# Token attention: ScalarE's full-precision copy of a projection behind the set's exponentials

## Chip, cores and metric

One core of one Trainium2 chip. The metric is the device time of one execution in microseconds (us). Engines: PE is TensorE, PEld its weight loads, ACT is ScalarE, DVE is VectorE, POOL is GpSimd, SP is SyncE.

## What is computed

The reference takes an image batch x (2, 128, 48, 48). It adds a convolutional neighbourhood attention, then treats the 48x48 positions as 2304 tokens of 128 channels, adds an attention over all tokens (8 heads of 48, a relative-position bias), and adds a gated expert layer (8 experts, the best 2). The change lies in the token attention alone:

```python
q = shape(hidden_states @ wq)
k = shape(hidden_states @ wk)
v = shape(hidden_states @ wv)
scores = jnp.einsum('bhqd,bhkd->bhqk', q, k)
scores = scores + compute_bias(rel_bias, S, S)
attn = jax.nn.softmax(scores.astype(jnp.float32), axis=-1).astype(scores.dtype)
out = jnp.einsum('bhqk,bhkd->bhqd', attn, v)
out = out.transpose(0, 2, 1, 3).reshape(B, S, N_HEADS * D_KV)
return out @ wo
```

Full precision is kept by splitting each factor into a rounded part and the remainder (hi and lo), so a product is three matmuls, or two where parts are stacked.

## The kernel before

The token attention (function `attention_stage`) works on 16 heads: 2 images by 8 heads. Its order is written out by hand. Each engine has its own block with a function `step(n, m, m_next, a)`, in which head n is scored and weighed while head m = n + 1 is projected. The first step (n is None) only projects head 0. The 15 steps n = 0 to 14 do both, step 15 only scores, and the last one finishes. Most steps lie in two hardware loops of two steps for each turn (function `run`, three turns and two turns), the rest is written out.

A step has 30 sets, numbered 0 to 29, five for each of the six query chunks of 384 tokens (`BAND`). `j` is the set's place in its chunk. A set holds two key pairs (a pair is two tiles of 128 keys), or one where j is 4. For a set TensorE computes the scores into `a_s` (four banks of PSUM, two for each pair; L1406 and L1411), VectorE adds the position bias near the diagonal (L1567), and ScalarE takes the exponentials into `a_p` (`exponentials`, L1530). TensorE weighs the values with them one set later (L1421, into `a_o`). Between these stand the row maxima of a later head or chunk: TensorE L1395 into `a_m`, VectorE L1594 and L1598 into `a_tm`.

Twelve sets of a step carry one projection of head m each: 15, 16, 18, 19, 20, 21, 23, 24, 25, 26, 28 and 29 (`PROJ_SET`). Sets 17, 22 and 27 carry the output product of the chunk before (L1429) in its place. All of them write one bank of PSUM, `misc`, named `a_x` in the trace. In a projection set:

- TensorE multiplies (L1388, three matmuls into `a_x`) and counts `proj`, then goes on with the set's scores, a row maximum and the weighing of the set before.
- ScalarE waits for `proj` and writes the rounded copy (L1510 into `a_k_hl` with a bias, or L1513 into `a_q_hh`). It then waits until GpSimd has split the projection before (`proj_lo`), and copies `a_x` in full precision into the one buffer `a_pf` (L1516), which counts `proj_kept`.
- GpSimd waits for `proj_kept` and subtracts the rounded copy from `a_pf` (L1344 for a key chunk, L1349 for a query chunk), which counts `proj_lo`.

Who waits for the full-precision copy: GpSimd's split, and TensorE, whose next use of `a_x` stands behind a wait for `proj_kept` (`take` in its `step`). That next use is the next set's projection or output product, and it stands ahead of the next set's scores in TensorE's queue. At the head's end, set 0 of the next step waits for all twelve splits:

```python
if i == 0:
    pe.wait_ge(s["proj_lo"], 2 * BANDS * n + 2 * BANDS)
score(n, a, SETS[i])
```

In sets with j = 0 ScalarE also empties `a_o` of the chunk before, behind the exponentials (`keep_out`, L1504 into `a_of`).

Of the kernel before, what the change touches and what calls it, by code (L numbers as in the profile page):

```python
# [1043 lines left out]
PROJ_SET = [15, 16, 18, 19, 20, 21, 23, 24, 25, 26, 28, 29]  # L1044
# [7 lines left out]
def far_side(kt, chunk):  # L1052

    return 0 if kt - CT * chunk <= 1 else 1


def near_cols(kt, chunk):

    d = (kt - CT * chunk) * TILE
    a, b = (0, d + TILE + REACH) if far_side(kt, chunk) == 0 else (d - REACH, BAND)  # L1060
    a, b = max(a, 0), min(b, BAND)
    return (a, b) if a < b else None
# [73 lines left out]
def attention_stage(env, x_hi, x_lo, tok, v_store, bias_store, max_store, w_head, w_o, w_f, loaded, expert_w):  # L1136
# [5 lines left out]
    with ExitStack() as ctx:  # L1142
# [28 lines left out]
        def misc_cols():  # L1171
            return misc[:, 0, 0:BAND]

        def chunk(c):
            return slice(c * BAND, (c + 1) * BAND)
# [12 lines left out]
        def run(eng, step):  # L1188


            step(None, 0, 1, 1)
            step(0, 1, 2, 0)
            for img, last in ((0, H1 - 2), (1, N - 4)):
                with eng.Fori(img * H1 // 2, last // 2) as it:
                    n = Head(eng, it * 2 + 1, img)
                    step(n, n + 1, n + 2, 1)
                    step(n + 1, n + 2, n + 3, 0)
                if img == 0:
                    step(H1 - 1, H1, H1 + 1, 1)
                    step(H1, H1 + 1, H1 + 2, 0)  # L1200
            step(N - 3, N - 2, N - 1, 1)
            step(N - 2, N - 1, None, 0)
            step(N - 1, None, None, 1)
            step(N, None, None, 0)

        def weighs(n):

            return n is not None and not (isinstance(n, int) and n == N)

        def left_over(n):  # L1210

            return n is not None and not (isinstance(n, int) and n == 0)

        def chunk_before(n, c):

            return (n, c - 1) if c else (n - 1, BANDS - 1)

        def has_before(n, c):
            return left_over(n) if c == 0 else weighs(n)

        def sets(n):

            return range(len(SETS) if not (isinstance(n, int) and n == N) else OUT + 1)
# [11 lines left out]
        def ring(a, g):  # L1235
            return (g + a * SLOTS) % P_RING

        def half(n):

            return n // 2 if isinstance(n, int) else n.number() // 2  # L1240
# [251 lines left out]
        @block.scalar  # L1492
        def _(act):
            act.sem_inc(s["exp"], 2)

            def split_qk(m):
                act.wait_ge(s["qk_in"], 16 * m + 16)
                act.activation(qk_hi[:, :], qk_f[:, :], ACT.Copy).then_inc(s["qk_hi"], 1)

            def keep_out(n, c):  # L1500
                act.wait_ge(s["weighted"], SLOTS * n + PAIRS * (c + 1))
                if c or not isinstance(n, int) or n:
                    act.wait_ge(s["z"], BANDS * n + c)
                act.activation(o_f[:, :], o_ps[:, 0, 0:BAND], ACT.Copy).then_inc(s["kept"], 1)  # L1504

            def project(m, b, i):
                which, c = PROJ[i]
                act.wait_ge(s["proj"], 2 * BANDS * m + i + 1)
                if which:
                    act.activation(k_hl[b][:, chunk(c)], misc_cols(), ACT.Identity,  # L1510
                                   bias=cst[:, C_ONE:C_ONE + 1]).then_inc(s["proj_hi"], 1)
                else:
                    act.activation(q_hh[b][:, chunk(c)], misc_cols(), ACT.Copy).then_inc(s["proj_hi"], 1)  # L1513
                if i or not isinstance(m, int) or m:
                    act.wait_ge(s["proj_lo"], 2 * BANDS * m + i)
                act.activation(proj_f[:, :], misc_cols(), ACT.Copy).then_inc(s["proj_kept"], 1)  # L1516

            def exponentials(n, a, g):
                c, j = divmod(g, PAIRS)
                sides = [far_side(kt, c) for kt in KEY_PAIRS[c][j]]  # L1520
                near = [near_cols(kt, c) for kt in KEY_PAIRS[c][j]]
                each = ((0, 2),) if sides[0] == sides[1] else ((0, 1), (1, 2))
                for first, last in each:
                    if any(near[first:last]):
                        kt = [KEY_PAIRS[c][j][k] for k in range(first, last) if near[k]][-1]
                        act.wait_ge(s["near"], len(NEAR) * n + NEAR.index((c, kt)) + 1)
                    else:
                        act.wait_ge(s["scores"], SLOTS * n + g + 1)
                    col = SUN - 1 if sides[first] == 0 else 0
                    ins = act.activation(probs[:, 2 * ring(a, g) + first:2 * ring(a, g) + last, :],  # L1530
                                         s_ps[:, 2 * (g % 2) + first:2 * (g % 2) + last, 0:BAND], ACT.Exp,
                                         bias=bias_s[a][:, col:col + 1])
                ins.then_inc(s["exp"], 1)

            def step(n, m, m_next, a):
                b = 1 - a
                if n is None:
                    split_qk(m)
                for i in sets(n):
                    c, j = divmod(i, SPC)  # L1540
                    if m is not None and i in PROJ_SET:
                        project(m, b, PROJ_SET.index(i))
                    if weighs(n):
                        if i == 0:
                            act.wait_ge(bs_in[a], 16 * (half(n) + 1))
                        for g in SETS[i]:
                            exponentials(n, a, g)
                    if j == KEEP and has_before(n, c):
                        keep_out(*chunk_before(n, c))
                    if n is not None and m is not None and i == QK_SET:  # L1550
                        split_qk(m)

            run(act, step)

        @block.vector
# [497 lines left out]
```

## Time and profile before

| what | value |
|---|---|
| median of 3 runs | 2985.46 us (2984.9 to 2990.46) |
| profiled execution | 2988.21 us |
| its span, first to last instruction | 2986.4 us |
| PE busy | 2727.9 us (91%) |
| DVE busy | 1875.3 us (63%) |
| ACT busy | 1492.9 us (50%) |
| POOL busy | 482.4 us (16%) |
| first projection of the token attention starts | 597.4 us |
| its last output product starts | 2428.1 us |

Busy time counts an engine's instructions with overlaps joined. The 1.8 us between the span and the execution's own time lie ahead of the first instruction and behind the last. Times in rows are us from the span's start; a row of the timeline is a start, a duration, the engine, the line, the operation, output and inputs, and in brackets how long the engine sat idle before and what released it.

### The profile page before, as it was taken

The page shows a single profiled execution, that of the slowest core. Times are in us where ns is not written, and L with a number is a line of the kernel's source. Part 1 is how long each engine was busy: PE and PEld are TensorE (multiplying, and loading weights), DVE is VectorE, ACT ScalarE, POOL GpSimd, SP SyncE. Part 2 cuts the span into 40 slices and gives each one's busy share as a digit, 9 for nine tenths or more (in the row PEclk, how much of TensorE's full clock was granted, in tenths as well). Part 3 has the DMA queues.
Part 4 walks back from the last instruction along what each step waited for, and adds up shares of the span by engine and source line. Part 5 has one row for each costly group of instructions (what it writes and reads, how often), then busy time and mean ns, then how long its engine had stood idle before and what let it go on. Part 6 is the DMA issues. An engine that isn't in the chain of part 4 may idle for free. (4 is left out here: it accounts for less than half of the span.)

```text
span 2986.4 us, 49601 instructions
## 1 busy us (share of the span) xinstructions
PE 2727.9 (91%) x15596; PEld 1757.2 (59%) x15596; DVE 1875.3 (63%) x3389; ACT 1492.9 (50%) x2373; POOL 482.4 (16%) x594
## 2 busy tenths in 40 slices
PE   5887878679999999999999999899999986999999
PEld 5767768435555455455555555455555465888887
DVE  4444351446666666666666666566666646788887
ACT  2262351435455455455455555455455444555555
POOL 1001001312112112112112112012112002121122
PEclk9988889769999999999999999999999976999999
DMA  3341330520000000000000000000000000000000
GB/s 122 87 63 36 75 49 9 163 85 3 12 14 3 13 14 3 13 14 3 12 13 3 12 14 3 13 14 3 12 12 1 1 1 1 4 7 4 7 4 8
DMA packets 111408, 69.26 MB, mean 23 GB/s; under 512 B 79896, under 2 KB 105048, under 8 KB 110208
## 3 DMA queue, kind: packets, MB, share of 16 engines
q1 hardware_dynamic: 108608, 55.30, 8.0%
q0 software_dynamic: 2304, 10.77, 2.3%
q8 instruction: 123, 2.02, 0.5%
q14 instruction: 85, 0.70, 0.2%
q10 hardware_dynamic: 288, 0.48, 0.0%
HBM read 45.16 MB, written 22.10 MB: 23 GB/s over the span
## 5 line engine op out<-in xcount | busy, mean ns | idle before, releaser
L1530 ACT ACTIVATE a_p<-a_s,a_bias_s 128x768 f32<-128x768 f32 (+1 forms) x912 | 743.6, 864 | 684.6 <-DVE a_s L1567 625.2
L1598 DVE TENSOR_REDUCE a_tm<-a_m 128x6 f32<-128x768 f32 x864 | 827.3, 958 | 205.8 <-PE a_m L1395 189.0
L1421 PE MATMUL a_o<-a_p,a_v 128*64 128x384 f32 x3456 | 664.9, 501 | 0.0
L1406 PE MATMUL a_s<-a_q_hh,a_k_hl 128*128 128x384 f32 x1728 | 432.4, 362 | 25.1 <-ACT a_p L1530 20.5
L1395 PE MATMUL a_m<-a_k_hl,a_q_hh 64*128 64x384 f32 x1728 | 350.1, 401 | 51.5 <-DVE a_tm L1598 27.3
L1406 PEld LDWEIGHTS a_s<-a_q_hh,a_k_hl 128*128 128x128 f32 x1728 | 286.2, 189 | 118.4 <-ACT a_p L1530 95.5
L1421 PEld LDWEIGHTS a_o<-a_p,a_v 128*64 128x64 f32 x3456 | 205.8, 136 | 251.5 <-issue 248.2
L1395 PEld LDWEIGHTS a_m<-a_k_hl,a_q_hh 64*128 64x128 f32 x1728 | 164.5, 186 | 319.8 <-DVE a_tm L1598 292.9
L1567 DVE SCALAR_TENSOR_TENSOR a_s<-a_bias_s,a_s 128x155 f32<-128x155 f32 (+2 forms) x448 | 161.3, 363 | 230.7 <-PE a_s L1411 228.5
L1411 PE MATMUL a_s<-a_q_lm,a_k_hl 64*128 64x384 f32 x1728 | 281.5, 395 | 0.0
L1369 POOL TENSOR_TENSOR tok<-tok,a_ho 128x384 f32<-128x384 f32 x96 | 96.2, 1002 | 900.6 <-DVE a_ho L1619 900.6
L1594 DVE TENSOR_TENSOR a_m<-a_m,a_bias_m 128x128 f32<-128x128 f32 (+2 forms) x640 | 130.5, 245 | 168.2 <-PE a_m L1395 164.9
L1854 ACT ACTIVATE e_wf<-e_h_ps 128x512 f32<-128x512 f32 x216 | 129.2, 598 | 194.7 <-PE e_h_ps L1816 194.7
L1894 DVE SCALAR_TENSOR_TENSOR e_wf<-e_g_ps,e_b,e_wf 128x512 f32<-128x512 f32 x216 | 162.2, 751 | 97.9 <-ACT e_wf L1854 62.3
L1411 PEld LDWEIGHTS a_s<-a_q_lm,a_k_hl 64*128 64x128 f32 x1728 | 133.0, 185 | 121.6 <-issue 121.6
L1902 DVE TENSOR_TENSOR e_alo<-e_wf,e_ahi 128x512 fp32r<-128x512 f32 x216 | 189.2, 876 | 0.0
L1344 POOL TENSOR_TENSOR a_k_hl<-a_pf,a_k_hl 64x256 fp32r<-64x256 f32 x192 | 112.9, 588 | 370.6 <-ACT a_pf L1516 363.1
L1941 POOL TENSOR_TENSOR t<-t,e_wf 128x512 f32 (+1 forms) x72 | 93.7, 1301 | 404.3 <-DVE e_wf L1910 404.3
L1349 POOL TENSOR_TENSOR a_q_lm<-a_pf,a_q_hh 128x384 fp32r<-128x384 f32 x96 | 96.2, 1002 | 258.7 <-ACT a_pf L1516 258.7
L1861 ACT ACTIVATE e_ahi<-e_wf 128x512 fp32r<-128x512 f32 x216 | 134.4, 622 | 0.5 <-DVE e_wf L1894 0.5
L1388 PE MATMUL a_x<-x_hi,a_qkhi 128*128 128x384 f32 x192 | 87.8, 457 | 19.7 <-DVE a_qklo L1624 15.7
L1510 ACT ACTIVATE a_k_hl<-a_x,cst 128x384 fp32r<-128x384 f32 x96 | 56.1, 585 | 99.3 <-PE a_x L1388 99.3
(235 smaller groups left out, 3920.3 us busy)
## 6 DMA issues: line engine op xcount, KB each, us to landing
n_k<-qk_store SPq DMA_DIRECT2D x36, 192.0 KB, 6.1
n_q<-qk_store POOLq DMA_DIRECT2D x36, 192.0 KB, 9.0
v_store<-v_sb SPq DMA_DIRECT2D x6, 1152.0 KB, 5.1
a_v<-v_store SPq DMA_DIRECT2D x16, 432.0 KB, 3.9
e_wf<-w SPq DMA_DIRECT2D x3, 1536.0 KB, 10.6
a_q_lm<-max_store SPq DMA_DIRECT2D x192, 1.5 KB
t<-x SPq DMA_DIRECT2D x2, 1152.0 KB, 7.6
qk_store<-c_k_hi SPq DMA_DIRECT2D x12, 192.0 KB, 1.9
```

Of the source, the lines that this page charges most:

```text
L1395: mm = pe.matmul(m_ps[:, k, 0:BAND], q_hh[b][rows(k), tile(qt)], every_other(k_hl[b], k, group), start=True, stop=True)
L1406: pe.matmul(s_ps[:, 2 * (g % 2) + k, 0:BAND], k_hl[a][:, tile(KEY_PAIRS[c][j][k])], q_hh[a][:, chunk(c)], start=True, stop=False)
L1411: mm = pe.matmul(s_ps[:, 2 * (g % 2) + k, 0:BAND], k_hl[a][rows(k), tile(KEY_PAIRS[c][j][k])], q_lm[a][rows(k), chunk(c)], start=False, st ...
L1421: mm = pe.matmul(o_ps[k * HALF:(k + 1) * HALF, 0, 0:BAND], vh[a][:, KEY_PAIRS[c][j][k], :], probs[:, 2 * ring(a, g) + k, :], start=(j == 0 ...
L1530: ins = act.activation(probs[:, 2 * ring(a, g) + first:2 * ring(a, g) + last, :], s_ps[:, 2 * (g % 2) + first:2 * (g % 2) + last, 0:BAND], ...
L1567: dve.scalar_tensor_tensor(sc, bias_s[a][:, u0:u0 + near[1] - near[0]], bias_s[a][:, side:side + 1], sc, ALU.subtract, ALU.add).then_inc(s ...
L1594: dve.tensor_tensor(sc, sc, bias_m[b][:, tab:tab + width], ALU.add).then_inc(s["max_near"], 1)
L1598: dve.tensor_reduce(to, m_ps[:, :, 0:BAND].rearrange("p b (t x) -> p b t x", x=TILE), AX.X, ALU.max).then_inc(s["max_read"], 1)
L1854: act.activation(silu[:, i % 2, :], h_ps[:, i % 2, 0:WIDE], ACT.Silu).then_inc(s["silu"], 1)
L1861: act.activation(a_hi[:, i % A_RING, :], a_f[:, i % A_RING, :], ACT.Copy).then_inc(s["hi"], 1)
L1894: dve.scalar_tensor_tensor(a_f[:, i % A_RING, :], g_ps[:, i % 2, 0:WIDE], b3_sb[:, i:i + 1], silu[:, i % 2, :], ALU.add, ALU.mult).then_in ...
L1902: dve.tensor_tensor(a_lo[:, i % LO_RING, :], a_f[:, i % A_RING, :], a_hi[:, i % A_RING, :].bitcast(F32), ALU.subtract).then_inc(s["lo"], 1)
```

## The change

In ScalarE's block the full-precision copy leaves `project` and becomes a function of its own, `keep_proj`, called behind the set's exponentials and ahead of `keep_out`. The waits and counts of each instruction stay as they are.

```diff
                 else:
                     act.activation(q_hh[b][:, chunk(c)], misc_cols(), ACT.Copy).then_inc(s["proj_hi"], 1)
+
+            def keep_proj(m, i):
+
                 if i or not isinstance(m, int) or m:
                     act.wait_ge(s["proj_lo"], 2 * BANDS * m + i)
                 act.activation(proj_f[:, :], misc_cols(), ACT.Copy).then_inc(s["proj_kept"], 1)
@@ -1545,6 +1548,8 @@
                         for g in SETS[i]:
                             exponentials(n, a, g)
+                    if m is not None and i in PROJ_SET:
+                        keep_proj(m, PROJ_SET.index(i))
                     if j == KEEP and has_before(n, c):
                         keep_out(*chunk_before(n, c))
```

ScalarE's queue of the kernel before, in a step, at sets 15 and 16. `a_pf` is the full-precision copy, `a_k_hl` the rounded one, `a_p` the exponentials; the waits are semaphores:

```order
L1510 ACTIVATE a_k_hl<-a_x,cst 128x384 [waits a_s_proj]
L1516 ACTIVATE a_pf<-a_x 128x384 [waits a_s_proj_lo]
L1530 ACTIVATE a_p<-a_s,a_bias_s 128x768 [waits a_s_near]
L1530 ACTIVATE a_p<-a_s,a_bias_s 128x768 [waits a_s_scores]
L1504 ACTIVATE a_of<-a_o 128x384 [waits a_s_z,a_s_weighted]
L1510 ACTIVATE a_k_hl<-a_x,cst 128x384 [waits a_s_proj]
L1516 ACTIVATE a_pf<-a_x 128x384 [waits a_s_proj_lo]
```

The copy stands second in the set, ahead of both exponentials.

The same place in the changed kernel (L1519 is the copy, L1533 the exponentials):

```order
L1510 ACTIVATE a_k_hl<-a_x,cst 128x384 [waits a_s_proj]
L1533 ACTIVATE a_p<-a_s,a_bias_s 128x768 [waits a_s_near]
L1533 ACTIVATE a_p<-a_s,a_bias_s 128x768 [waits a_s_scores]
L1519 ACTIVATE a_pf<-a_x 128x384 [waits a_s_proj_lo]
L1504 ACTIVATE a_of<-a_o 128x384 [waits a_s_z,a_s_weighted]
L1510 ACTIVATE a_k_hl<-a_x,cst 128x384 [waits a_s_proj]
```

The copy has moved past two exponentials, and the emptying of `a_o` now stands behind it.

TensorE's queue in both kernels, from the end of set 25's scores to the first scores of set 26 (L1411 is the scores' second part, L1395 a row maximum, L1421 the weighing, L1388 the projection):

```order
L1411 MATMUL a_s<-a_q_lm,a_k_hl 128x384 x4
L1395 MATMUL a_m<-a_k_hl,a_q_hh 128x384 [waits a_s_max_read]
L1395 MATMUL a_m<-a_k_hl,a_q_hh 128x384
L1421 MATMUL a_o<-a_p,a_v 64x384 [waits a_s_exp]
L1421 MATMUL a_o<-a_p,a_v 64x384
L1388 MATMUL a_x<-x_hi,a_qkhi 128x384 [waits a_s_proj_kept]
L1388 MATMUL a_x<-x_hi,a_qklo 128x384
L1388 MATMUL a_x<-x_lo,a_qkhi 128x384
L1406 MATMUL a_s<-a_q_hh,a_k_hl 128x384 [waits a_s_exp]
```

Nothing moves on TensorE: set 26's projection waits for `proj_kept`, which set 25's copy counts, and the scores of set 26 stand behind it.

## Rows read from the trace of the kernel before

**Rows 1.** Busy time by stretch (stretch, length, busy PE, PEld, DVE, ACT, POOL, clock, DMA).
```profile
713.00:2320.00 1607.00, 1552.94 (x8803) 838.37 (x8801) 1073.74 (x2115) 860.00 (x1273) 278.98 (x351) 1.00 0.06 9
```
**Rows 2.** Waits of PE from 713 to 2322 us: total us, times, longest.
```profile
PE a_s L1406 <- ACT a_p L1530: 14.8, 54, 0.7
PE a_m L1395 <- DVE a_tm L1598: 13.1, 34, 0.6
PE a_m L1395 <- issue: 10.1, 4, 3.4
```
**Rows 3.** Tile a_pf: all its copies, then the timeline of head 0's first ones.
```profile
L1516 ACT ACTIVATE a_pf<-a_x x192: 481/485/513, 599.2 to 2321.3; 128x384 f32<-128x384 f32 x192
...
599.25 0.48 ACT L1516 ACTIVATE a_pf<-a_x 128x384 f32<-128x384 f32 x1
599.78 0.69 PE L1388 MATMUL a_x<-x_hi,a_qkhi 128*128 128x384 f32 x1 [1.05 <-ACT a_pf L1516]
```
**Rows 4.** Timeline of sets 20 and 21 of one step.
```profile
1280.66 0.86 PE L1406 MATMUL a_s<-a_q_hh,a_k_hl 128*128 128x384 f32 x4
1282.22 1.70 ACT L1530 ACTIVATE a_p<-a_s,a_bias_s 128x768 f32<-128x768 f32 x2 [0.40 <-DVE a_s L1567]
1282.97 0.44 PE L1388 MATMUL a_x<-x_hi,a_qkhi 128*128 128x384 f32 x1
1283.61 0.98 PE L1406 MATMUL a_s<-a_q_hh,a_k_hl 128*128 128x384 f32 x4
1283.81 0.49 ACT L1504 ACTIVATE a_of<-a_o 128x384 f32<-128x384 f32 x1
```
**Rows 5.** Timeline, sets 16, 26, 23, 28: exponentials, and the next writer of a_x.
```profile
1266.32 1.69 ACT L1530 ACTIVATE a_p<-a_s,a_bias_s 128x768 f32<-128x768 f32 x2 [0.28 <-DVE a_s L1567]
1267.95 0.94 PE L1429 MATMUL a_x<-a_wof,a_of 128*128 128x130 f32 x6
...
1304.11 1.69 ACT L1530 ACTIVATE a_p<-a_s,a_bias_s 128x768 f32<-128x768 f32 x2 [0.37 <-DVE a_s L1567]
1305.86 0.94 PE L1429 MATMUL a_x<-a_wof,a_of 128*128 128x130 f32 x6
...
1293.65 1.69 ACT L1530 ACTIVATE a_p<-a_s,a_bias_s 128x768 f32<-128x768 f32 x2 [0.54 <-DVE a_s L1567]
1295.28 0.44 PE L1388 MATMUL a_x<-x_hi,a_qkhi 128*128 128x384 f32 x1
...
1311.87 1.84 ACT L1530 ACTIVATE a_p<-a_s,a_bias_s 128x384 f32<-128x384 f32 x3 [0.21 <-PE a_s L1411]
1313.92 0.44 PE L1388 MATMUL a_x<-x_hi,a_qkhi 128*128 128x384 f32 x1
```
**Rows 6.** Timeline, set 24 and its next projection, then set 29 and the next step's scores.
```profile
1297.12 0.90 ACT L1530 ACTIVATE a_p<-a_s,a_bias_s 128x768 f32<-128x768 f32 x1
1298.72 0.44 PE L1388 MATMUL a_x<-x_hi,a_qkhi 128*128 128x384 f32 x1
...
1315.50 0.91 ACT L1530 ACTIVATE a_p<-a_s,a_bias_s 128x768 f32<-128x768 f32 x1
1315.70 1.00 POOL L1349 TENSOR_TENSOR a_q_lm<-a_pf,a_q_hh 128x384 fp32r<-128x384 f32 x1 [2.96 <-ACT a_pf L1516]
1317.36 0.96 PE L1406 MATMUL a_s<-a_q_hh,a_k_hl 128*128 128x384 f32 x4
```
**Rows 7.** Two loop edges: PE's idle time, and the stretches that follow (columns as rows 1).
```profile
980.84 0.44 PE L1395 MATMUL a_m<-a_k_hl,a_q_hh 64*128 64x384 f32 x2 [2.00 <-issue]
981.00:985.00 4.00, 3.42 (x18) 1.65 (x18) 3.15 (x7) 1.57 (x2) 0.00 (x0) 1.00 0.03 8
...
1205.36 0.44 PE L1395 MATMUL a_m<-a_k_hl,a_q_hh 64*128 64x384 f32 x2 [2.60 <-issue]
1206.00:1209.00 3.00, 3.00 (x12) 1.74 (x13) 2.19 (x5) 0.36 (x1) 0.00 (x0) 0.51 0.00 0
```

## Prediction

> **What bounds the kernel now.** I read the stretch first. In the 1607 us of token attention in which a head is scored while the next is projected, TensorE is busy for 1552.94 us, 97%, at a granted clock of 1.00, its upper level of 2.4 GHz; VectorE is busy for 1073.74 us and ScalarE for 860.00 us, 67% and 54% [rows 1]. So what holds TensorE back here is added to the time. Then the waits of TensorE in that stretch: 14.8 us for exponentials, 13.1 us for the reading of row maxima, and 10.1 us at loop edges, 38 us in all [rows 2]. None of it is a wait for the full-precision copy. That wait exists in the program and shows only where nothing lies beside the copies: in head 0's projections TensorE sits idle until the copy is done [rows 3]. The question is whether the moved copy makes this wait show in the other heads.
>
> **What the change moves.** It adds and removes no work. 192 copies [rows 3] are 12 for each of 16 heads. The 12 of head 0 have no exponentials beside them and stay where they are in time. The other 180 stand in 15 steps and move past the exponentials of their set. On ScalarE they pass two, three or one ACTIVATE; on TensorE, VectorE, GpSimd and SyncE no row moves, and no DMA moves.
>
> **What ScalarE gains: nothing.** The exponentials might start earlier without the copy ahead of them. But in the two-pair sets ScalarE sat idle for 0.21 to 0.54 us before them until VectorE's bias addition or the scores were done [rows 4, 5], and in the one-pair sets they follow the scores closely. Their start is set by TensorE's scores. I take 0.
>
> **What TensorE loses: the next use of the bank a_x.** I work out when it can start. Work behind exponentials on ScalarE starts 0.11 us before their end, as a_of does (1283.81 against 1282.22 + 1.70 = 1283.92) [rows 4]. The copy takes 0.485 us in the median, and TensorE starts 0.05 us behind it (599.25 + 0.48 to 599.78) [rows 3]. So the next writer of a_x can start 0.43 us after the exponentials end, and the pause is that time less the start it has now.
>
> - **Sets 15, 20, 25** (j = 0). Set 20's exponentials end at 1283.92, so set 21's projection starts at 1284.35 and not at 1282.97 [rows 4]: a pause of 1.38 us. The set is short on TensorE, since only one pair is weighed in it. Three of them: 4.14 us a head.
> - **Sets 16, 21, 26** (j = 1, output product next). Set 16: 1266.32 + 1.69 + 0.43 = 1268.44 against 1267.95, 0.49 us; set 26: 1304.11 + 1.69 + 0.43 = 1306.23 against 1305.86, 0.37 us [rows 5]. Something comes off. TensorE's four score matmuls took 0.98 us in set 21 and 0.86 us in set 20 [rows 4], because set 21 waited for set 20's second exponential; behind the new pause that one is done. That returns 0.12 us: 0.37 and 0.25 us. With set 21 like set 26, 0.87 us a head.
> - **Sets 18, 23, 28** (j = 3). Set 23: 1293.65 + 1.69 + 0.43 = 1295.77 against 1295.28, 0.49 us. Set 28: 1311.87 + 1.84 + 0.43 = 1314.14 against 1313.92, 0.22 us [rows 5]. For set 18 I take the middle, 0.35 us. Together 1.06 us.
> - **Sets 19 and 24** (one pair, a projection next). Set 24: 1297.12 + 0.90 + 0.43 = 1298.45, ahead of 1298.72 [rows 6]. No pause.
> - **Set 29** (one pair, the next step's scores wait for GpSimd). The copy would end at 1315.50 + 0.91 - 0.11 + 0.49 = 1316.79; the split takes 1.00 us, and with a handover of 0.05 us on either side the scores start at 1317.89 and not at 1317.36 [rows 6]: 0.53 us. Three of the 15 step ends are loop edges (two in the loop of three turns, one in that of two), where TensorE idles for 2 us or more anyway [rows 2, 7]; there it costs nothing.
>
> What is queued behind the pausing instruction is the set's scores, hence its bias additions and exponentials, hence the next copy: each set moves as a whole, and the pauses add up. Behind the copy on ScalarE, the emptying of a_o moves later by some 0.4 us, which nobody meets, since the weighing that needs it stands behind the next set's scores on TensorE. GpSimd's splits start later, but it is busy for 279 us of 1607 [rows 1].
>
> **The sum.** 4.14 + 0.87 + 1.06 = 6.07 us a head, by 15 heads 91.1 us. Twelve step ends by 0.53 us are 6.4 us. Together **97.5 us slower**. The rows are from an execution of 2988.21 us, 0.1% above the median of 2985.46; on the median the sum gives **3083 us**.
>
> Bounds for what the rows do not show. Below: all of TensorE's waits for exponentials and row maxima, 27.9 us [rows 2], could be slack that swallows pauses; then 97.5 - 27.9 = 69.6 us, 3055 us. Above: if the 0.12 us does not come back (45 times, 5.4 us) and the loop edges pay too (1.6 us), 3090 us, and for each fall of the clock some 1.5 us more. I take the sum itself, since those waits come at other places of the queue than the pauses.
>
> TensorE's clock needs a look, as the pauses come 45 times at 1.38 us. At one loop edge TensorE idled for 2.60 us and the granted clock was 0.51 afterwards, its lower level; at another it idled for 2.00 us and the clock stayed at 1.00 [rows 7]. 1.38 us is below both, so I charge nothing. The Trainium skill speaks against the change here: the page "TensorE: Matmul & The Clock Gate", section "A second HAM failure mode: psum-queue depth-cycling", tells of a kernel whose TensorE idled briefly and often between groups of matmuls, so that the clock swung between its two levels. By that rule the sum would be the one of the third rival below; the idle 2.00 us at a clock of 1.00 speaks against it.
>
> **Rivals.**
>
> 1. *The pauses are partly swallowed.* TensorE waits at other places vanish as VectorE and ScalarE get time to catch up. For it: 27.9 us of such waits [rows 2]. Against it: they are short (0.7 us at most) and TensorE is busy for 97%. It gives about 3055 us.
> 2. *Faster.* The copy did hold the exponentials, TensorE's 14.8 us of waits for them [rows 2] go, and the copy is still done in time: 2985.5 - 14.8 = 2971 us. It decides if exponentials could start so early that they end 0.43 us before the next use of a_x, in set 20 by 1282.54 and not 1283.92. Against it: they wait for scores that TensorE itself makes [rows 4, 5].
> 3. *The clock falls.* Each long pause brings a stretch at the lower level. 3 us at 0.51 [rows 7] lose about 1.5 us of work: 45 by 1.5 is 68 us more, 3151 us.
> 4. *Nothing to measure.* TensorE does not really wait for the copy where the queue says so, and the time stays within 0.2% of 2985.5 us (6 us, about what a measurement here can tell from no change). Against it: the wait shows in head 0 [rows 3].
>
> **How the numbers follow.** The forecast has a chance of 0.82, rival 1 0.08, rival 3 0.06, rival 2 0.02 and rival 4 0.02. The predicted time is 3083 us. The range reaches from 3050, just below rival 1, to 3108, which is 3090 and a dozen falls of the clock; it leaves out rivals 2 to 4. Faster by over 0.2%: 0.02. Within: 0.02. Slower: 0.82 + 0.08 + 0.06 = 0.96.
>
> **What would show it.** In the changed kernel's waits, TensorE's line 1388 waits for a_pf for about 4.1 + 1.06 us a head, 78 us, and line 1429 for some 13 us, where before neither showed. From the start of set 20's exponentials to set 21's projection it should be 2.13 us, where it is 0.75 us now (1282.22 to 1282.97) [rows 4]. Scores at step ends wait for GpSimd's a_q_lm for some 0.5 us. Busy times stay as they are, and the granted clock stays 1.00 in that stretch. The forecast is wrong if these waits appear and the time does not follow (other waits shrank: rival 1), if the copy is done before the bank is wanted (rivals 2 and 4), or if the clock falls below 1.00 behind the pauses (rival 3).

## The result, and the profile after

The changed kernel takes **3083.43 us** in the median of 4 runs (3078.3 to 3085.78), the kernel before 2985.18 us beside it. The ratio is 1.0324, with a 95% interval of 1.0305 to 1.0342: slower by 98 us, where 97.5 us were forecast. The spans of the two profiled executions differ by 95.9 us (3082.3 less 2986.4).

First the busy time of the changed kernel from 713 to 2420 us, in the columns of [rows 1], then TensorE's waits in the same stretch (total us, times, longest).

```profile
713.00:2420.00 1707.00, 1559.74 (x8840) 843.83 (x8836) 1080.88 (x2120) 871.28 (x1279) 281.69 (x353) 1.00 0.06 9
```

```profile
PE a_x L1388 <- ACT a_pf L1519: 70.7, 89, 1.3
PE a_x L1429 <- ACT a_pf L1519: 17.4, 44, 0.5
PE a_s L1406 <- ACT a_p L1533: 15.0, 50, 0.8
PE a_m L1395 <- DVE a_tm L1603: 13.2, 35, 0.6
PE a_m L1395 <- issue: 9.4, 4, 2.8
PE a_s L1406 <- POOL a_q_lm L1349: 7.0, 11, 0.8
```

TensorE is as busy as in [rows 1], in a stretch that is 100 us longer (the two stretches hold about the same work, 8840 matmuls against 8803), and the granted clock is 1.00 as before (it falls at loop edges alone, at two of them in the kernel before and at all three here). From set 15's projection of the first step to the last output product both kernels run the same 8928 matmuls, and TensorE is busy for 1575 us in both. The first two waits and the last are new against [rows 2]; they make 95.1 us. The three in the middle were there before, at the same size.

Now sets 15 and 16 of one step of the changed kernel, in the timeline; they answer to [rows 4, 5].

```profile
1296.85 1.69 ACT L1533 ACTIVATE a_p<-a_s,a_bias_s 128x768 f32<-128x768 f32 x2 [0.78 <-DVE a_s L1572]
...
1298.43 0.49 ACT L1519 ACTIVATE a_pf<-a_x 128x384 f32<-128x384 f32 x1
...
1298.98 0.44 PE L1388 MATMUL a_x<-x_hi,a_qkhi 128*128 128x384 f32 x1 [1.31 <-ACT a_pf L1519]
...
1299.60 0.86 PE L1406 MATMUL a_s<-a_q_hh,a_k_hl 128*128 128x384 f32 x4
...
1301.31 1.70 ACT L1533 ACTIVATE a_p<-a_s,a_bias_s 128x768 f32<-128x768 f32 x2 [0.92 <-DVE a_s L1572]
...
1302.89 0.49 ACT L1519 ACTIVATE a_pf<-a_x 128x384 f32<-128x384 f32 x1
...
1303.53 0.93 PE L1429 MATMUL a_x<-a_wof,a_of 128*128 128x130 f32 x6 [0.52 <-ACT a_pf L1519]
```

The exponentials end at 1298.54 and the projection of set 16 starts at 1298.98, 0.44 us later, after an idle 1.31 us. ScalarE now sits idle for longer ahead of its exponentials (0.78 and 0.92 us, against 0.40 and 0.28 us [rows 4, 5]): it was not the engine that gained, as they start 2.20 us behind the projection of set 15 in both kernels. The score matmuls of set 16 take 0.86 us and no longer 0.98.

### The profile page after: what moved, and what is told of

Read it like the earlier page. It is cut to its first block and busy times, and to the rows that moved or that the text cites. A ratio compares the mean times of both kernels' runs of the same rounds, so it can differ in the third digit from the quotient of the medians.

```text
span 3082.3 us, 49601 instructions
## 1 busy us (share of the span) xinstructions
PE 2728.8 (89%) x15596; PEld 1760.5 (57%) x15596; DVE 1878.6 (61%) x3389; ACT 1501.6 (49%) x2373; POOL 484.1 (16%) x594
## 5 line engine op out<-in xcount | busy, mean ns | idle before, releaser
L1533 ACT ACTIVATE a_p<-a_s,a_bias_s 128x768 f32<-128x768 f32 (+1 forms) x912 | 744.0, 865 | 767.6 <-DVE a_s L1572 701.9
L1421 PE MATMUL a_o<-a_p,a_v 128*64 128x384 f32 x3456 | 665.8, 502 | 0.0
L1395 PE MATMUL a_m<-a_k_hl,a_q_hh 64*128 64x384 f32 x1728 | 347.3, 398 | 49.4 <-DVE a_tm L1603 27.4
L1421 PEld LDWEIGHTS a_o<-a_p,a_v 128*64 128x64 f32 x3456 | 205.9, 136 | 252.7 <-issue 249.4
L1395 PEld LDWEIGHTS a_m<-a_k_hl,a_q_hh 64*128 64x128 f32 x1728 | 164.2, 186 | 311.0 <-DVE a_tm L1603 285.7
L1411 PE MATMUL a_s<-a_q_lm,a_k_hl 64*128 64x384 f32 x1728 | 281.3, 394 | 0.0
L1411 PEld LDWEIGHTS a_s<-a_q_lm,a_k_hl 64*128 64x128 f32 x1728 | 133.1, 185 | 121.6 <-issue 121.6
L1388 PE MATMUL a_x<-x_hi,a_qkhi 128*128 128x384 f32 x192 | 87.7, 457 | 91.4 <-ACT a_pf L1519 75.9
L1388 PEld LDWEIGHTS a_x<-x_hi,a_qkhi 128*128 128x128 f32 x192 | 37.0, 193 | 154.4 <-ACT a_pf L1519 120.2
```

What stands on the lines that cost most here:

```text
L1395: mm = pe.matmul(m_ps[:, k, 0:BAND], q_hh[b][rows(k), tile(qt)], every_other(k_hl[b], k, group), start=True, stop=True)
L1411: mm = pe.matmul(s_ps[:, 2 * (g % 2) + k, 0:BAND], k_hl[a][rows(k), tile(KEY_PAIRS[c][j][k])], q_lm[a][rows(k), chunk(c)], start=False, st ...
L1421: mm = pe.matmul(o_ps[k * HALF:(k + 1) * HALF, 0, 0:BAND], vh[a][:, KEY_PAIRS[c][j][k], :], probs[:, 2 * ring(a, g) + k, :], start=(j == 0 ...
```

## Experiments

The theory is the prediction's: TensorE waits for the bank `a_x`, which the moved copy empties late. The main rival is that any moved copy costs something, through ScalarE or GpSimd. All edits are made to the changed kernel.

**The copy moved in sets 15, 20 and 25 alone.** In the other sets it stays directly behind the rounded copy:

```diff
                     if m is not None and i in PROJ_SET:
                         project(m, b, PROJ_SET.index(i))
+                        if i not in (15, 20, 25):
+                            keep_proj(m, PROJ_SET.index(i))
...
-                    if m is not None and i in PROJ_SET:
+                    if m is not None and i in PROJ_SET and i in (15, 20, 25):
                         keep_proj(m, PROJ_SET.index(i))
```

> The copy stands behind the exponentials in sets 15, 20 and 25 alone. Bank theory (TensorE waits for the bank that the copy empties): three pauses of 1.38 us by 15 heads are 62 us, and the score matmuls of sets 16, 21 and 26 lose their wait for the exponentials of the set before (0.12 us, 45 times, 5.4 us), so 2985.2 + 62.0 - 5.4 = 3042 us. Rival (every moved copy costs about the same, as GpSimd or ScalarE gets late): 45 of 180 copies, a quarter of 98 us, 3010 us.

Measured: 3042.61 us, ratio 1.0186 (1.0171 to 1.02). A quarter of the copies makes 57 us, and the rival's 3010 us is out.

**Moved in sets 19 and 24 alone** (the same edit with `(19, 24)`).

> The copy stands behind the exponentials in sets 19 and 24 alone. Bank theory: the copy is done before the bank is wanted, no pause, 2985 us within 3 us. Rival (every moved copy costs about the same): 30 of 180 copies, a sixth of 98 us, 3002 us.

Measured: 2982.79 us, ratio 0.999 (0.9981 to 1.0). These copies cost nothing: moving one behind an exponential is free where the bank is not wanted yet.

**Moved in set 29 alone** (`(29,)`).

> The copy stands behind the exponentials in set 29 alone, so GpSimd's last split of a head ends later and the next step's scores wait for it. By the changed kernel's trace the 15 step ends got longer by 7.4 us in all: 2992.6 us, between 2991 and 2995. Rival (the step end has slack): 2985 us.

Measured: 2994.14 us, ratio 1.0029 (1.0018 to 1.0039), slower by 8.7 us. The step end has no slack.

**Moved in sets 16, 21, 26, 18, 23 and 28 alone.**

> The copy stands behind the exponentials in sets 16, 21, 26 and 18, 23, 28 alone. Bank theory: pauses of 0.49, 0.34 and 0.37 us and some 0.07 us each for a slower handover in the loops, 1.40 us a head; 0.36, 0.50 and 0.23 us behind 18, 23 and 28, of which set 19 gives back 0.33 us: 2.16 us by 15 heads are 32 us, 3018 us. Rival (every moved copy costs the same): half of 98 us, 3034 us.

Measured: 3015.4 us, ratio 1.0093 (1.0078 to 1.0108). The rival's 3034 us is out. The four parts add up to 57.2 - 2.7 + 8.7 + 29.9 = 93 us, and the whole change makes 98. By the traces, from set 15 of the first step to the last output product, they make 55.5 - 0.3 + 7.4 + 32.0 = 94.6 us, and the whole change 95.7.

**The copy between the exponentials of the two pairs.**

```diff
                         for g in SETS[i]:
                             exponentials(n, a, g)
-                    if m is not None and i in PROJ_SET:
+                            if g == SETS[i][0] and m is not None and i in PROJ_SET:
+                                keep_proj(m, PROJ_SET.index(i))
+                    elif m is not None and i in PROJ_SET:
                         keep_proj(m, PROJ_SET.index(i))
```

> The copy stands between the exponentials of the set's first and second pair (behind them in sets of one pair). Bank theory: it ends 0.80 us earlier than behind both, so sets 15, 20 and 25 pause for 0.58 us instead of 1.38 and the other two-pair sets not at all: 45 by 0.58 is 26 us, less 5.4 us of score matmuls that no longer wait for exponentials, plus 7.4 us at step ends, 2985.2 + 28 = 3013 us. Rival (what costs is the second exponential, now late by 0.37 us as in the kernel before): no gain at all, 2985 us, or a loss in all two-pair sets like that of the change, 3083 us.

Measured: 3010.68 us, ratio 1.0082 (1.0062 to 1.0103). Its waits for the copy, from TensorE's waits:

```profile
PE a_x L1388 <- ACT a_pf L1519: 22.7, 44, 0.5
...
PE a_s L1406 <- POOL a_q_lm L1349: 7.4, 12, 0.8
```

Some 0.5 us in each of the 45 places where the long pause was, nothing at the output products, and the step ends as in the changed kernel. In set 15 the second exponential starts 3.37 us behind the projection, where it is 3.00 us in the kernel before and in the changed kernel, and no other wait of TensorE grows by it. In the trace the stretch from set 15 of the first step to the last output product is 28.4 us longer than in the kernel before, as expected.

**The bank wanted later.** In sets 16, 21 and 26 TensorE projects behind the set's scores, and ScalarE makes the rounded copy behind the exponentials; the full-precision copy stays behind the exponentials everywhere:

```diff
+                    late = weighs(n) and j == 1
-                    if m is not None and i in PROJ_SET:
+                    if m is not None and i in PROJ_SET and not late:
                         projection()
                     if weighs(n):
...
                         score(n, a, SETS[i])
+                    if m is not None and i in PROJ_SET and late:
+                        projection()
```

> The copy stays behind the exponentials in all sets, but in sets 16, 21 and 26 TensorE projects behind the set's scores, not ahead of them, and ScalarE's rounded copy stands behind the exponentials there. So the bank is wanted some 2 us later. Bank theory: the pause of 1.38 us goes; the second pair's scores wait for the exponentials of the set before for some 0.58 us in place of 0.12, and the output product behind is late by some 0.05 us in place of 0.32 to 0.46: about 0.77 us for two sets where the change costs 1.75, so 45 by 0.95 is 43 us less, 3041 us (3030 to 3050). Rival (what costs is that the copy is late, wherever TensorE wants the bank): 3083 us or more, as the copies of these sets are later still.

Measured: 3046.42 us, ratio 1.02 (1.018 to 1.0219); against the changed kernel's 1.0324, 37 us come back, where 43 were expected. TensorE's waits:

```profile
PE a_s L1406 <- ACT a_p L1539: 25.5, 105, 0.8
...
PE a_x L1388 <- ACT a_pf L1525: 13.1, 45, 0.4
```

The 45 long waits are gone, though the copies that TensorE waited for there, those of sets 15, 20 and 25, come no earlier: they start 3.78 us behind their projection, as in the changed kernel. The waits of the output products are gone from the list, too; at set 16 in the loop steps 0.07 us of idle time is left. The 13.1 us are sets 18, 23 and 28, which the edit does not touch. What came in their place are the waits of the scores for exponentials. So it is not the late copy that costs, but its lateness against TensorE's next use of the bank.

**Which wait stands last.** Ahead of an output product TensorE waits for the copy (`take`) and for the emptied `a_o`. The edit exchanges the two:

```diff
-                pe.wait_ge(s["kept"], BANDS * n + c + 1)
...
-                        take((s["out"], BANDS * pn + pc + 1))
+                        pe.wait_ge(s["kept"], BANDS * pn + pc + 1)
                         if pc == 0:
                             pe.wait_ge(wo_in[a if c else b], 16 * (half(pn) + 1))
+                        take((s["out"], BANDS * pn + pc + 1))
```

> As the changed kernel, but ahead of each output product TensorE waits for the emptied a_o first and for the copy of the bank last. In the loop steps the two waits are instructions of their own, and the one behind the copy's seems to cost 0.10 us (45 by two thirds): some 3 us less, 3080 us. Rival (the 0.10 us is not of the second wait): 3083 us.

Measured: 3077.45 us, ratio 1.0301 (1.0281 to 1.0321), which overlaps the changed kernel's interval: by the time alone this is unclear. The trace tells it. A loop step of the changed kernel, then of this one, in the timeline (PEld is the weight load ahead of the matmul):

```profile
1302.89 0.49 ACT L1519 ACTIVATE a_pf<-a_x 128x384 f32<-128x384 f32 x1
...
1303.53 0.74 PEld L1429 LDWEIGHTS a_x<-a_wof,a_of 128*128 128x128 f32 x6 [0.78 <-issue]
```

```profile
1299.29 0.49 ACT L1519 ACTIVATE a_pf<-a_x 128x384 f32<-128x384 f32 x1
...
1299.83 0.74 PEld L1428 LDWEIGHTS a_x<-a_wof,a_of 128*128 128x128 f32 x6 [0.68 <-ACT a_pf L1519]
1299.83 0.94 PE L1428 MATMUL a_x<-a_wof,a_of 128*128 128x130 f32 x6 [0.42 <-ACT a_pf L1519]
```

The matmul starts 0.05 us behind the copy, where in the changed kernel it takes 0.15 us (1302.89 + 0.49 = 1303.38 to 1303.53). Here the copy releases the weight load itself. In the changed kernel's loop steps the trace has the wait for the copy on an instruction of its own ahead of the weight load (the weight load's idle time ends by `issue`). In the ten loop steps all three output products start earlier by 0.08 to 0.10 us. In the five written-out steps they start later by as much: there the trace shows the two cases the other way round, 0.05 us in the changed kernel and 0.14 us here. So the output products give back 1.5 us and not 3.

**Both copies behind the exponentials.** The rounded copy, too, moves, and stands just ahead of the full-precision one (`project` is called where `keep_proj` is).

> The rounded copy, too, stands behind the set's exponentials, just ahead of the full-precision one. Bank theory: each pause grows by the start-to-start time of the rounded copy, 0.48 us (key chunks) or 0.38 us (query chunks), 4.5 us a head, 68 us; and in set 23 TensorE's row maximum needs that set's rounded keys, which adds some 1.7 us a head, 26 us: 3083 + 94 = 3177 us, at least 3150. Rival (the order of exponentials and copies on ScalarE does not matter once the full-precision copy is late): 3083 us.

Measured: 3217.24 us, ratio 1.0759 (1.0736 to 1.0782), 40 us over the expectation. Two idle times of TensorE in its timeline, and the busy time of the stretches behind each:

```profile
864.00 0.44 PE L1388 MATMUL a_x<-x_hi,a_qkhi 128*128 128x384 f32 x1 [1.78 <-ACT a_pf L1519]
...
878.71 0.69 PE L1395 MATMUL a_m<-a_k_hl,a_q_hh 64*128 64x384 f32 x2 [2.60 <-ACT a_k_hl L1510]
```

```profile
865.00:868.00 3.00, 3.00 (x12) 1.78 (x13) 0.86 (x4) 0.73 (x1) 0.29 (x1) 0.51 0.00 0
868.00:878.00 10.00, 7.67 (x47) 4.41 (x43) 5.32 (x8) 5.11 (x9) 2.19 (x3) 1.00 0.13 16
878.00:889.00 11.00, 10.29 (x33) 4.59 (x34) 3.30 (x5) 2.61 (x6) 2.17 (x3) 0.53 0.00 0
```

The pauses grew about as expected, but the granted clock fell to its lower level behind set 23's wait of 2.60 us, and also behind a pause of 1.78 us. From set 15 of the first step to the last output product, the same 8928 matmuls as in the changed kernel, TensorE is idle for 80 us more, where 94 us were expected, and busy for 54 us more (1630 against 1575 us). The 40 us are these 54, which the lower clock adds to the same matmuls, less the 14 by which the idle time falls short. The third rival of the prediction shows here, at pauses that are longer by a little.

**The same with set 23's rounded copy left ahead.** This takes out the wait of 2.60 us and leaves the pauses of some 1.8 us.

```diff
+                    if m is not None and i == 23:
+                        project(m, b, PROJ_SET.index(i))
                     if weighs(n):
...
                     if m is not None and i in PROJ_SET:
-                        project(m, b, PROJ_SET.index(i))
+                        if i != 23:
+                            project(m, b, PROJ_SET.index(i))
                         keep_proj(m, PROJ_SET.index(i))
```

> Both copies stand behind the exponentials as in the run before that moved both, but in set 23 the rounded copy stays ahead of them, so that TensorE's row maximum there has its keys in time. Pauses alone: the changed kernel's 3083 us and 4.0 us a head for the rounded copy in the other sets, 60 us: 3143 us at a granted clock of 1.00 in the stretch. Theory a (the clock fell for set 23's wait of some 2.6 us alone): 3143 us, no lower clock but at loop edges. Theory b (pauses of 1.8 us behind sets 15, 20 and 25 make it fall too, as in one place of that run): some ten stretches of 3.4 us at the lower clock, each 1.0 to 1.7 us, 3155 us or more.

Measured: 3156.38 us, ratio 1.057 (1.0552 to 1.0588), which is theory b. Two of its pauses in the timeline, then the stretches around the first and behind the second:

```profile
868.84 0.45 PE L1388 MATMUL a_x<-x_hi,a_qkhi 128*128 128x384 f32 x1 [1.69 <-ACT a_pf L1519]
...
869.48 1.35 PE L1406 MATMUL a_s<-a_q_hh,a_k_hl 128*128 128x384 f32 x4
...
969.86 0.45 PE L1388 MATMUL a_x<-x_hi,a_qkhi 128*128 128x384 f32 x1 [1.78 <-ACT a_pf L1519]
```

```profile
860.00:869.00 9.00, 6.75 (x39) 3.80 (x38) 5.42 (x12) 4.77 (x10) 2.34 (x4) 1.00 0.00 0
869.60:873.00 3.40, 3.40 (x15) 2.07 (x15) 1.22 (x4) 1.09 (x2) 0.27 (x1) 0.50 0.00 0
...
970.00:974.00 4.00, 3.93 (x23) 2.18 (x23) 1.73 (x4) 1.99 (x4) 1.07 (x2) 1.00 0.05 0
```

Then the stretch from set 15 of the first step to the last output product, in the changed kernel and in this run:

```profile
702.05:2427.76 1725.71, 1575.17 (x8928) 852.83 (x8926) 1090.97 (x2139) 880.67 (x1293) 284.95 (x357) 1.00 0.06 9
...
695.72:2501.07 1805.35, 1612.60 (x8928) 874.62 (x8926) 1090.94 (x2139) 861.36 (x1293) 284.13 (x357) 0.97 0.06 8
```

Behind an idle 1.69 us the clock is at 0.50, and the four score matmuls take 1.35 us in place of 0.86. Behind a longer idle time, 1.78 us, it stays at 1.00. In all the clock fell behind 24 of the 45 pauses of 1.69 to 1.78 us (some ten were expected) and not behind the other 21. For the same matmuls TensorE is busy for 37 us longer than in the changed kernel, which is the clock's part, and idle for 42 us longer, where the pauses alone were to bring 60 us. The Trainium skill's section "A second HAM failure mode: psum-queue depth-cycling" (page "TensorE: Matmul & The Clock Gate") agrees with this run: short, frequent idle times between groups of matmuls, here a wait for a bank of PSUM, make the clock swing between its levels.

## Why the prediction was right, and where its terms were not

The table sets the terms beside the trace: for 15 heads, the time from one writer of `a_x` to the next in the changed kernel less that in the kernel before, summed.

| place | predicted us | measured us |
|---|---|---|
| behind sets 15, 20, 25 | 62.1 | 62.0 |
| behind sets 16, 21, 26 | 13.0 | 15.2 |
| behind sets 18, 23, 28 | 15.9 | 16.2 |
| behind set 19 | 0 | -5.0 |
| behind set 24 and sets 17, 22, 27 | 0 | -0.1 |
| step ends | 6.4 | 7.4 |
| sum | 97.5 | 95.7 |

- **The mechanism held.** TensorE waits for the bank at the three places that were named, the long pauses are 1.38 us each, ScalarE gains nothing, and the runs that move a part of the copies cost what that part's pauses cost. The waits at line 1388 make 70.7 us and not 78, as a wait counts from the end of the matmul before, some 0.07 us behind the start that the next one had in the kernel before (1.31 us of idle time in a pause of 1.38).
- **The 0.12 us that sets 16, 21 and 26 give back** came, since the scores are shorter, but in the ten loop steps the handover of the bank to the output product takes 0.15 us and not 0.05. The row that I took the handover from [rows 3] is of a projection, which waits for the copy alone and takes 0.05 us in the loop steps, too. An output product waits for the emptied `a_o` as well; in a loop step the wait for the copy is then an instruction of its own ahead of the weight load, and that costs some 0.10 us, as the run with the waits exchanged shows. Set 21, taken to be like set 26, has the smaller pause: 0.13 us against 0.26 in the written-out steps.
- **Set 19 was mis-sized: it gives 5.0 us back.** This is the first rival's mechanism, at one place of the set. In the kernel before, set 19's row maximum waited for VectorE, as the timeline shows:

```profile
1276.15 0.44 PE L1388 MATMUL a_x<-x_hi,a_qkhi 128*128 128x384 f32 x1
...
1276.72 0.96 DVE L1598 TENSOR_REDUCE a_tm<-a_m 128x6 f32<-128x768 f32 x1
...
1277.74 0.44 PE L1395 MATMUL a_m<-a_k_hl,a_q_hh 64*128 64x384 f32 x2
...
1280.03 0.44 PE L1388 MATMUL a_x<-x_hi,a_qkhi 128*128 128x384 f32 x1
```

VectorE's reading ends at 1277.68 and the next row maximum starts at 1277.74. In the changed kernel the pause ahead of set 19's projection gives VectorE its time:

```profile
1312.08 0.44 PE L1388 MATMUL a_x<-x_hi,a_qkhi 128*128 128x384 f32 x1 [0.29 <-ACT a_pf L1519]
...
1312.30 0.96 DVE L1603 TENSOR_REDUCE a_tm<-a_m 128x6 f32<-128x768 f32 x1
...
1313.44 0.34 PE L1395 MATMUL a_m<-a_k_hl,a_q_hh 64*128 64x384 f32 x2
...
1315.64 0.44 PE L1388 MATMUL a_x<-x_hi,a_qkhi 128*128 128x384 f32 x1
```

The reading ends at 1313.26, ahead of TensorE, and the set takes 3.56 us and not 3.88: 0.32 us of set 18's pause of 0.36 come back. The runs agree: with the copies moved in sets 16, 21, 26, 18, 23 and 28 alone set 19 gives back 5.0 us, and with those of sets 19 and 24, or of 15, 20 and 25, it gives back nothing.

- **Step ends.** The twelve that are no loop edge got longer by 0.48 to 0.80 us, where 0.53 was forecast: 8.0 us and not 6.4. At the one in the fence below the copy and the split run about as forecast, but the scores start 0.26 us behind the split (1357.60 to 1357.86), not 0.05. It is so at the seven of the twelve whose next step lies in a loop, where the trace has the wait for the split and one more wait as instructions of their own; at the other five it is 0.05 us. The three loop edges, priced at nothing, changed by +0.90, -0.46 and -1.02 us, as the idle time there differs from run to run.

```profile
1356.04 0.48 ACT L1519 ACTIVATE a_pf<-a_x 128x384 f32<-128x384 f32 x1
...
1356.60 1.00 POOL L1349 TENSOR_TENSOR a_q_lm<-a_pf,a_q_hh 128x384 fp32r<-128x384 f32 x1 [1.89 <-ACT a_pf L1519]
...
1357.86 0.97 PE L1406 MATMUL a_s<-a_q_hh,a_k_hl 128*128 128x384 f32 x4 [0.68 <-POOL a_q_lm L1349]
```

- **The clock: the outcome was right, the argument was not.** I charged nothing because 1.38 us is below an idle time of 2.00 us that left the clock at 1.00 [rows 7]. One idle time that did no harm is no bound. The clock stayed behind all 45 pauses of the changed kernel, 1.31 us of idle time each, and fell behind 24 of 45 that were 0.4 to 0.5 us longer. At the loop edge where 2.00 us had left it at 1.00, it fell behind a shorter idle time in the run that moved both copies:

```profile
1037.19 0.44 PE L1395 MATMUL a_m<-a_k_hl,a_q_hh 64*128 64x384 f32 x2 [1.41 <-issue]
...
1038.60:1042.00 3.40, 3.40 (x12) 1.62 (x13) 2.56 (x6) 2.06 (x3) 0.00 (x0) 0.50 0.00 0
```

So the length of an idle time alone does not decide, and what else does is not shown. That 45 pauses of 1.31 us cost nothing in clock is measured; the reason given for it does not hold.

The misses go both ways, 3.2 us up (2.2 at the output products, 1.0 at the step ends) and 5.0 us down, so the sum is nearer than its terms, and that is luck.

## What to carry to other kernels

An engine with idle time can still set the pace through what it frees: a copy out of PSUM has to be done before its bank is wanted next, and the price of moving it is the end of the work that it is put behind, plus the copy, less the start of the next writer, summed place by place. Where that difference is negative (sets 19 and 24) the move is free. Before calling a pause a plain loss of its length, look at what else the paused engine was waiting for in that set, and at the granted clock behind the pauses: 45 of 1.31 us left it at 1.00, and of 45 of 1.69 to 1.78 us 24 did not.

## What the runs showed of the hardware that was not expected

- A wait of TensorE that stands as an instruction of its own ahead of the weight load adds about 0.10 us to the handover: 0.15 us in the loop steps of the changed kernel, against 0.05 us with the two waits exchanged, where the copy releases the weight load itself. With two such waits, at the step ends ahead of loop steps, it is 0.26 us.
- The granted clock fell to 0.50 behind 24 of 45 pauses of 1.69 to 1.78 us and stayed at 1.00 behind the other 21. At one loop edge an idle time of 2.00 us left it at 1.00 [rows 7], and one of 1.41 us at the same place in another run did not.
